# Decayed graph aggregation: both halves of x on ScalarE's queue, and the first load of adj in two half-partition DMAs

**Profiler page.** One profiled execution on the slowest core, in us unless ns is written; L12 is line 12 of the kernel. 1 busy time (PEld: TensorE's weight loads), 2 busy tenths in 40 slices (PEclk: granted clock), 3 DMA queues, 4 the chain that ended last, 5 costly groups with the idle time before them and its releaser, 6 DMA issues.

```text
span 725.5 us, 10446 instructions
## 1 busy us (share of the span) xinstructions
PE 623.6 (86%) x3402; PEld 241.0 (33%) x3467; DVE 392.0 (54%) x736; ACT 552.9 (76%) x614; POOL 58.6 (8%) x126
## 2 busy tenths in 40 slices
PE   2746999898888998898888988889988998989994
PEld 2611333243333433243333433334332433334332
DVE  0875454556546564556554664555555565546612
ACT  0234999778788887778788887788877787888994
POOL 5050000001000010001000010000100010000100
PEclk9998999999999999999999999999999999999997
DMA  8999999999999999999999999999999999999300
GB/s 247 422 407 419 413 409 407 409 407 416 409 414 411 430 409 415 407 408 416 407 420 418 408 396 408 411 408 408 376 418 412 387 398 384 409 428 373 130 17 15
DMA packets 21030, 274.03 MB, mean 378 GB/s; under 512 B 3377, under 2 KB 3441, under 8 KB 4497
## 3 DMA queue, kind: packets, MB, share of 16 engines
q1 hardware_dynamic: 18896, 269.79, 91.5%
q0 software_dynamic: 2032, 2.93, 1.2%
q10 hardware_dynamic: 80, 1.05, 0.7%
HBM read 270.57 MB, written 2.10 MB: 376 GB/s over the span
## 4 chain that ended last, share of the span: by engine, by line
DMA 68%; PE 11%; DVE 11%; issue 6%; POOL 1%; ACT 1%; SPq 1%; DVEq 1%; POOLq 0%
DMA adj_ring<-in_adj_blocks 66%; DVE masks L409 7%; PE count L605 4%; PE acc L613 4%; DMA left_half<-support 2%; PE totals L579 1%; DVE left_wts L456 1%; POOL left_support L311 1%; DVE support L449 1%; DVE sums L463 1%; SPq L210 0%; DVEq L512 0%; DVE halves L486 0%; ACT wts L384 0%; PE acc L629 0%
## 5 line engine op out<-in xcount | busy, mean ns | idle before, releaser
L384 ACT ACTIVATE wts<-count 128x1024 uint16<-128x1024 f32 x512 | 498.9, 1023 | 109.9 <-PE count L605 109.9
L409 DVE TENSOR_SCALAR masks<-adj_ring 128x1024 bf16<-128x1024 f32 x512 | 325.0, 687 | 272.9 <-DMA adj_ring<-in_adj_blocks 233.1
L605 PE MATMUL count<-masks,within 128*128 128x512 bf16 x986 | 302.4, 386 | 14.8 <-DMA masks<-carries_sb 8.1
L613 PE MATMUL acc<-wts,support 128*128 128x512 bf16 x998 | 302.5, 382 | 7.4 <-ACT sums L365 5.5
L613 PEld LDWEIGHTS acc<-wts,support 128*128 128x128 f16 x1024 | 100.6, 98 | 133.0 <-ACT sums L365 11.0
L579 PE MATMUL totals<-masks,one_row 128*32 128x512 bf16 x1024 | 103.5, 400 | 47.4 <-DVE masks L409 47.4
L605 PEld LDWEIGHTS count<-masks,within 128*128 128x128 bf16 x1024 | 78.2, 99 | 130.3 <-issue 61.7
L579 PEld LDWEIGHTS totals<-masks,one_row 128*32 128x32 bf16 x1024 | 26.2, 94 | 151.2 <-DVE masks L409 104.0
L300 POOL DMA_DIRECT2D masks<-carries_sb x34 | 20.9, 615 | 543.6 <-ACT carries_sb L356 543.6
L456 DVE TENSOR_SCALAR left_wts<-carries 64x512 uint16<-64x512 f32 x34 | 23.6, 694 | 17.6 <-PE carries L596 16.7
L352 ACT ACTIVATE totals_sb<-totals 128x512 bf16<-128x512 f32 x34 | 20.3, 597 | 8.3 <-PE totals L579 7.7
(11 more groups left out here) (76 smaller groups left out, 137.1 us busy)
## 6 DMA issues: line engine op xcount, KB each, us to landing
adj_ring<-in_adj_blocks SPq DMA_DIRECT2D x128, 2048.0 KB, 18.1
out<-result POOLq DMA_DIRECT2D x7, 256.0 KB, 7.9
x_cols<-in_x_columns ACTq DMA_DIRECT2D x1, 1024.0 KB, 8.1
x_cols<-in_x_columns SPq DMA_DIRECT2D x1, 1024.0 KB, 11.8
masks<-carries_sb POOLq DMA_DIRECT2D x30, 32.0 KB, 6.5
out<-result SPq DMA_DIRECT2D x1, 256.0 KB, 2.0
left_support<-support POOLq DMA_DIRECT2D x8, 4.0 KB, 7.6
left_half<-support POOLq DMA_DIRECT2D x4, 2.0 KB, 11.2
```

Source lines behind the costliest of these rows:

```text
L384: act.activation(wts[i % WTS][:, :].bitcast(u16), count[i % 2][:, :], ACT.Relu, scale=128.0).then_inc(wts_ready, 1)
L409: dve.tensor_scalar(masks[:, slot(i, last), :], adj_ring[i // LOAD % RING][:, i % LOAD, :], 0.0, None, ALU.not_equal).then_inc(mask_ready, 1)
L605: add = mm(count[i % 2][:, rows], within[:, :], mask_of(i, c, last), start=True, stop=True, skip_group_check=True)
L613: add = mm(acc[c][:, :], support[:, BLOCKS - 1 - i, :, :].rearrange("p s d -> p (s d)"), wts[i % WTS][:, c * RUN:(c + 1) * RUN], start=i = ...
```

**Old kernel.**

- median of 3 runs: 727.62 us (726.85 to 729.18)
- profiled execution, its own time: 727.23 us
- its span: 725.5 us
- TensorE, ScalarE, VectorE busy: 86%, 76%, 54% of the span
- adj's queue (q1): 269.79 MB, 91.5% of 16 engines' span
- granted TensorE clock, mean: 0.985

**Reference program.**

```
x: (8192, 64) f32; adj: (8192, 8192) f32 of 0 and 1; weight: (64, 64); bias: (64,)
support = x @ weight
mask = (adj != 0);  rank = cumsum(mask, axis=1);  deg = rank[:, -1:]
k    = minimum(deg, 100);  pos = rank - (deg - k)
w    = mask * where(pos > 0, 0.5 ** (k - pos), 0)
out  = w @ support + bias
return layernorm(x + out, axis=-1, eps=1e-5)
```

**Modification.** The lower half of x is issued from ScalarE's queue, ahead of the upper half, and no longer from SyncE's. The first 2 MB load of adj is split into two DMAs of 1 MB on SyncE's queue: partitions 64 to 127, then 0 to 63. VectorE waits for both before the first masks. Loads 1, 2, ... are as before.

```diff
@@ sync
             for h in range(2):
                 sp.dma_start(w_sb[h * D:(h + 1) * D, :], weight).then_inc(w_loaded, 16)
-            sp.dma_start(x_cols[0:D, :], x_columns[:, 0:N // 2]).then_inc(lower_loaded, 16)
...
-            for n in range(RING):
+            for first in (D, 0):
+                rows = slice(first, first + D)
+                sp.dma_start(adj_ring[0][rows, :, :], adj_blocks[0, 0, rows, :, :])\
+                  .then_inc(adj_loaded[0] if first == 0 else upper_half_loaded, 16)
+            for n in range(1, RING):
                 load(0, n)
@@ scalar
+            act.dma_start(x_cols[0:D, :], x_columns[:, 0:N // 2]).then_inc(lower_loaded, 16)
             act.dma_start(x_cols[D:P, :], x_columns[:, N // 2:N]).then_inc(upper_loaded, 16)
@@ vector
                 for n in loads:
+                    if n == 0:
+                        dve.wait_ge(upper_half_loaded, 16)
                     dve.wait_ge(adj_loaded[n % RING], (n // RING + 1) * 16)
```

More of the change, by code:

```diff
@@ L181, in bass_decayed_graph_layernorm @@
         adj_loaded = [sem(f"adj_loaded{r}") for r in range(RING)]
+        upper_half_loaded = sem("upper_half_loaded")
         mask_ready = sem("mask_ready")
```

**Estimate beforehand.** The stream of adj was taken to bound the kernel: half-width loading delays it 4.4 us (9.5 against 5.1 us), part of it saved, so 727.6 + 3.5 = 731.1 us, range 722.5 to 732.8.

**Outcome.** Change in run time: +0.68%.

The changed kernel takes 732.4 us (731.77 to 733.48) against 727.6 us before: a ratio of 1.0068, 95% interval 1.0057 to 1.0079, so 4.8 us slower. The span of the profiled execution went from 725.5 to 731.0 us. 731.1 us had been forecast.

The account below looks back on a forecast made before the run.

Parts of the forecast that it names:

- The stream bounds the kernel, so a loss at its start stays: From 20 us on adj's stream fills the DMA engines at 411 to 416 GB/s; a start delay or gain stays.
- The size of the loss: At the start of adj's stream: 4.4 us later, of which 3.5 us was taken, giving 731.1 us.
- The sum: First load of adj: 2.1 MB takes 9.5 us at 221 GB/s, 5.1 us at 411, so the stream is 4.4 us later.
- The discount of 0.9 us: At the start, full-width loads mixing in and one DMA issue fewer ahead of adj save part: 3.5 us, not 4.4.
- Why opposite halves would not add up: While x and adj's first load move: all engines write one half at once, so both halves together give no more than one.
- The late x is hidden: At the start, x lands about 4 us later than at 14 us; four loads in flight in the ring hide this.
- opposite halves go at 411 GB/s together: Rival for the starting loads: all 4.2 MB at 411 GB/s, 4.4 us earlier or slightly more, 723.0 us; faster: chance 0.29.
- x is slow because of where it is read: Rival for x's loads: adj's halves run at full rate and nothing changes; within 0.3%: chance 0.17.

**Why the prediction was right, and where its steps were not.**

**The main cause.** A DMA that stays in one half of the partitions keeps the DMA engines full and moves about 213 GB/s, where one over all 128 moves about 411. The change turns the first 2.1 MB of adj from one full-width DMA into two half-width ones: 2.1/0.213 - 2.1/0.411 = 4.7 us. Measured were 4.8 us (727.6 to 732.4 us). With the split of adj alone, x loaded as before, the kernel took 732.3 us, beside 727.85 us for the kernel before; with two DMAs of the same 1 MB that each cover all partitions, and x as in the change, 728.44 us, which can't be told from before (ratio 1.0004, 0.9995 to 1.0014).

**The stream bounds the kernel, so a loss at its start stays.** Right. In the kernel before the DMA engines are full from 3 to 670 us (a share of 0.99 or more), and in the changed kernel the windows of the last loads repeat those of before 5 us later. The other sign shows the same: with x at full width the rate from 3 to 8 us was 365 GB/s and the kernel took 722.52 us, 5.4 us less than the 727.89 us of the kernel before beside it.

**The size of the loss.** Two terms were off. The sum gave 4.4 us, from 221 GB/s as a mean over 2 to 14 us; the changed kernel, which loads nothing but halves from 3 to 24 us, moved 213 in that time, and with it the sum is 4.7 us. The discount of 0.9 us for full-width loads that mix in and for one DMA issue fewer ahead of adj was unfounded: SyncE issues as many DMAs before load 1 as it did, and the low rate lasted 10 us longer (to 24 and not 14 us), all of the 9.8 us that 2.1 MB take at 213 GB/s. Hence 731.1 us forecast and 732.4 measured.

**Why opposite halves would not add up.** The forecast took as evidence that in the kernel before both halves of x, one from each queue, had been in flight together at 221 GB/s. That step was misread. The DMA view of the kernel before from 3 to 7 us has this as its only queue:

```profile
DMA packets 56, 0.92 MB, mean 229 GB/s; under 512 B 0, under 2 KB 0, under 8 KB 0
## 3 DMA queue, kind: packets, MB, share of 16 engines
q10 hardware_dynamic: 56, 0.92, 102.2%
```

All 56 packets are of ScalarE's queue and none of SyncE's, though the lower half was issued at 2.06 us: the halves were served one after the other, and the rate said nothing of what they do together. In the changed kernel the lower half of x has the engines to itself too, to about 7.7 us, and then the upper half of x shares them with the upper half of adj, so the lower half of x never met the upper half of adj, with which the change was to pair it. Even if opposite halves did add up, they would hardly have met here: that the forecast held against this rival was luck as far as the changed kernel goes. When opposite halves were made to meet, by loading the upper half of x first so that the lower half ran beside the upper half of adj, the rate from 8 to 14 us was 249 and not 213 GB/s, far from double, and the kernel took 731.59 us. The conclusion held by this run and not by the evidence given for it. The Trainium skill, SBUF — State Buffer, section "Can I just issue two DMAs to hit both halves?", says that two such DMAs gained 6% over one. The trace agrees that they are far from adding up; the gain it shows in that stretch is larger, 17%, though single halves alone varied from 197 to 239 GB/s. That all engines write to one half at the same moment is an inference; no view here shows an engine by itself.

**The late x is hidden.** Right, though it was 5.3 us late (19.3 and not 14.0 us) and not 4. With x back at 13.91 us and the split kept, 732.3 us; with x at 16.2 us and no half-width load of adj, 728.44 us. Neither time follows x. The four loads in the ring keep the queue fed meanwhile: in the changed kernel SyncE issued the fifth load at 27.4 us, and the three full loads behind the split one, 6.3 MB from 24 us on at 411 GB/s, last to about 39 us (an estimate from these numbers).

**The rivals.** That opposite halves go at 411 GB/s together (723.0 us) is excluded by the 249 GB/s where they did meet. That x is slow because of where it is read, so that halves of adj would run at full rate, is excluded by the split of adj alone: adj lies in one piece in memory and its halves moved 197 to 221 GB/s. The number of partitions is not it either: a load to the 64 partitions from 32 to 95 moved 401 GB/s over 2 us (358 over 3 us), and 32 in one half 220. The Trainium skill, SBUF — State Buffer, section Door 1: The DMA port swizzle, says that partitions 0 to 63 reach only the 8 even ones of 16 ports and 64 to 127 only the odd ones; these rates agree. The gain with x at full width came with another layout of x in memory, and no run keeps the layout and changes the width of x alone; the term for the width (4.7 us) leaves 0.7 us of its 5.4 us unexplained.

**What to carry to other kernels.**

In a kernel bound by its loads, look at the GB/s beside the DMA share: in these runs a full share at half the rate marked the loads that stayed in one half of the partitions. A load should span both halves of the partitions, and if a tile must be split, split it along its columns; two DMAs on opposite halves, even from two queues, did not make up for it here. When a layout is changed to gain width, keep a large dimension outermost, and check the share: where the source of x had an outer dimension of 2, it was 0.13, as of 2 engines in 16.

**What the runs showed of the hardware that was not expected.**

- Partitions 32 to 95 in one DMA moved 401 GB/s over 2 us and 358 over 3 us, against 411 for all 128, while 32 partitions within one half moved 220, as much as 64 there.
- Of two DMAs from two queues, the one issued some 1.3 us earlier took all the packets in the 4 us from 3 to 7 us of the kernel before (56 to 0). In the changed kernel, from 8 to 14 us, both queues were served, with 51 and 39 packets.
- A source with an outer dimension of 2 left the two DMAs of x with a share of 0.13, as of 2 of 16 engines, and 53 GB/s, and the kernel took 770.56 us.
